# Mamba scan loop: the second state sum of each pair of half blocks moves behind TensorE's other pieces

**Profiler page.** The page is one execution under the profiler, slowest core; times in us unless marked ns, Lnnn a source line. Parts: engine busy times, 40 slices in busy tenths (PEclk is TensorE's granted clock), DMA queues, the critical chain, the costliest instruction groups (busy, mean ns, idle before and its releaser), DMA issues. The chain is left out here.

```text
span 1241.5 us, 17333 instructions; the slowest of 8 cores (1228.8 to 1241.5 us)
## 1 busy us (share of the span) xinstructions
PE 1005.3 (81%) x6750; PEld 743.4 (60%) x6750; DVE 944.2 (76%) x932; ACT 669.1 (54%) x1095; POOL 836.0 (67%) x481
## 2 busy tenths in 40 slices
PE   2335898999899989989998998999899965978224
PEld 0112675777677677757766776777588744946212
DVE  1894977997898779878977987897888915345786
ACT  2227557846864675587567657755975321312223
POOL 0245868987996888699779978987999911121610
PEclk8666899999999889999998999999999977987566
DMA  8106001301400130022003101300220008000000
GB/s 246 62 21 213 1 18 50 122 1 36 149 39 1 53 136 1 19 81 90 1 19 117 54 1 53 136 1 2 86 86 1 26 9 228 3 1 1 1 0 17
DMA packets 37905, 67.73 MB, mean 55 GB/s; under 512 B 21440, under 2 KB 28352, under 8 KB 32192
## 3 DMA queue, kind: packets, MB, share of 16 engines
q1 hardware_dynamic: 37824, 66.63, 16.6%
HBM read 61.12 MB, written 5.51 MB: 54 GB/s over the span
## 5 line engine op out<-in xcount | busy, mean ns | idle before, releaser
L872 POOL TENSOR_TENSOR m_h<-m_h,m_c_b 128x1024 f32<-128x1024 f32 x256 | 599.4, 2365 | 108.8 <-DVE m_h L964 108.8
L964 DVE TENSOR_TENSOR_SCAN m_h<-m_dA,m_bu 128x1024 f32<-128x1024 f32 x256 | 571.7, 2271 | 53.7 <-PE m_bu L455 33.4
L711 ACT ACTIVATE m_dA<-m_delta,m_a_neg 128x504 f32<-128x504 f32 x512 | 333.3, 708 | 50.8 <-DVE m_h L964 50.8
L455 PE MATMUL m_bu<-m_diag,m_duT 64*128 64x256 f32 x2048 | 276.5, 404 | 57.2 <-DVE m_h L964 57.1
L455 PEld LDWEIGHTS m_bu<-m_diag,m_duT 64*128 64x128 f32 x2048 | 188.3, 191 | 162.8 <-DVE m_h L964 93.2
L476 PE MATMUL m_y<-m_ident,m_h 128*128 128x128 f32 x2048 | 257.1, 280 | 1.2 <-POOL m_h L872 1.1
L476 PEld LDWEIGHTS m_y<-m_ident,m_h 128*128 128x128 f32 x2048 | 229.7, 144 | 35.0 <-issue 30.7
L893 POOL TENSOR_TENSOR m_diag<-m_ident,m_bT 128x1024 f32<-128x1024 f32 x32 | 61.5, 1921 | 18.1 <-ACT m_bT L755 18.1
L535 PE MATMUL m_bank_q<-m_w_in,m_xg 128*128 128x128 f32 x512 | 64.2, 280 | 0.0
L619 PE MATMUL m_bank_q<-m_w_out,m_sz 128*128 128x256 f32 x256 | 60.4, 380 | 1.6 <-DVE m_xtok L1022 0.9
L535 PEld LDWEIGHTS m_bank_q<-m_w_in,m_xg 128*128 128x128 f32 x512 | 61.3, 196 | 0.7 <-issue 0.7
(11 more groups left out here) (294 smaller groups left out, 1311.9 us busy)
## 6 DMA issues: line engine op xcount, KB each, us to landing
m_c_b<-c_scr SPq DMA_DIRECT2D x32, 1024.0 KB, 6.5
m_xg<-in_xT SPq DMA_DIRECT2D x32, 128.0 KB, 2.7
m_xtok<-in_x SPq DMA_DIRECT2D x8, 512.0 KB, 5.9
m_cg<-in_cT SPq DMA_DIRECT2D x8, 512.0 KB, 5.9
w_ternary<-m_c_b SPq DMA_DIRECT2D x2, 1024.0 KB, 3.9
t_w<-w_ternary SPq DMA_DIRECT2D x2, 1024.0 KB, 12.1
b_tern<-w_quantised SPq DMA_DIRECT2D x1, 1536.0 KB, 14.1
m_w_in<-in_w_in SPq DMA_DIRECT2D x1, 1024.0 KB, 7.3
```

What stands on the lines that cost most here:

```text
L455: last = nc.tensor.matmul(out, duT[rows, k % 3, tau, :], diag[rows, (4 * j + nq) % DIAG_RING, tau], start=True, stop=True)
L711: nc.scalar.activation(dA[:, block_no % DA_RING, :, n, :, 1:], by_tile(delta[:, k % DELTA_RING, :])[:, :, :, 1:], ACT.Exp, scale=a_neg[:, ...
L872: nc.gpsimd.tensor_tensor(h[:, s % H_RING], h[:, s % H_RING], c_b[:, nq].rearrange("p n (h b t) -> p h b n t", h=2, t=P)[:, half], ALU.mul ...
L964: nc.vector.tensor_tensor_scan(h[:, s % H_RING].rearrange("p b n t -> p (b n t)"), dA[:, block_no % DA_RING, half * 2:half * 2 + 2].rearra ...
```

**Old kernel.**

- median of 3 runs: 1247.02 us (1245.56 to 1353.17)
- profiled execution, its own time: 1243.31 us
- span of its slowest core: 1241.5 us
- PE busy: 1005.3 us, 81%
- PE weight loads busy: 743.4 us, 60%
- DVE busy: 944.2 us, 76%
- POOL busy: 836.0 us, 67%
- ACT busy: 669.1 us, 54%
- scans, L964: 571.7 us, 256 of 2271 ns
- multiplications by C, L872: 599.4 us, 256 of 2365 ns
- products, L455: 276.5 us, 2048 matmuls, 57.2 us idle ahead of them
- state sums, L476: 257.1 us, 2048 matmuls, 1.2 us idle ahead of them

**Reference program.**

```python
xz = jnp.einsum('bld,ed->bel', hidden_states, W_in)
x, z = jnp.split(xz, 2, axis=1)
xc = silu(causal_conv(x, conv_w) + conv_b)            # kernel size 4, by channel
dt, Bm, Cm = jnp.split(jnp.einsum('bdl,ed->ble', xc, W_x), ...)
delta = jax.nn.softplus(jnp.einsum('blr,dr->bdl', dt, W_dt) + b_dt)
def step(state, inp):                                  # 512 channels x 16 states
    d_t, b_t, c_t, u_t = inp
    dA = jnp.exp(d_t[..., None] * A)
    state = dA * state + (d_t * u_t)[..., None] * b_t[:, None, :]
    y_t = jnp.einsum('bdn,bn->bd', state, c_t)
    return (state, y_t)
...
y = ys.transpose(1, 2, 0) + D[None, :, None] * xc
out = jnp.einsum('bdl,ed->ble', y * silu(z), W_out) + b_out
```

**Patch.** TensorE's order in a pair was: the two products, the two state sums, the pieces of the even slot, the pieces of the odd slot. Now it is: the two products, the first state sum, the pieces of the even slot, the pieces of the odd slot, the second state sum. (`s` is odd at the second call, so `s - LAG` there is the same half block as `s - LAG + 1` was.) No operation is added or taken away, and no other engine's program is changed.

```diff
@@ -676,9 +676,8 @@
                             if 0 <= j < NG:
                                 bu_half(s)
                                 bu_half(s + 1)
-                            for gone in (s - LAG, s - LAG + 1):
-                                if 0 <= gone < SLOTS * NG:
-                                    sum_half(gone)
+                            if 0 <= s - LAG < SLOTS * NG:
+                                sum_half(s - LAG)
                         if 0 <= j < NG:
                             scan_piece(j, m, i)
                         if i >= 0:
@@ -687,6 +686,8 @@
                             if j == -1 and m == 12:
                                 pe.wait_ge(rest_in, 16 * 9)
                             pre_piece(g, m)
+                        if m % 2 == 1 and 0 <= s - LAG < SLOTS * NG:
+                            sum_half(s - LAG)
                         if j == -1:
                             scores_weight(m)
                             weights.pe(pe, nc, 2 * m)
```

**After the run.** New time over old: 0.9769, so faster.

The kernel takes 1216.99 us (median of 4 runs, 1215.38 to 1217.51) against 1246.29 us before: a ratio of 0.9769 (95% interval 0.9749 to 0.9788), 29 us or 2.3% faster. The forecast was 1231 us and 16 us; the time lies near the lower end of the stated range, and "faster by over 2%" had been given a chance of 0.25. Executions in which the cores of one die ran longer at a lower clock are left out of every ratio here, and where a profiled execution was such a one, the slots are read from the other die's cores.

A forecast was written before the change was run, and what follows sets the result against it. No engine was far ahead: TensorE fullest but waiting for scans, VectorE setting part of the pace and waiting for ScalarE. Gains of 24 us less 8 us at the gates gave net 16 us: 1231 us, range 1212 to 1251.

The forecast's parts named there:

- the pieces come about 0.98 us sooner: In each pair of the Mamba loop, a piece comes about 0.98 us sooner, as two state sums take 1.97 us.
- the convolution waits: VectorE's 19 waits for ScalarE ahead of the convolution average 1.03 us; 15 us of 19.6 were to go.
- the logarithm waits: VectorE's 14 waits ahead of the logarithm correction would give 14 us; half, 7 us, taken as ScalarE works almost without gap.
- eight groups: The convolution and logarithm gains were scaled from the profiled 7.3 groups to eight, making 24 us.
- the two gains together: Gain from the convolution waits and the logarithm waits in the loop, 24 us for eight groups.
- the gates: At slots 10 and 18 the gate waits for the last second sum; loss about 1 us each group, 8 us.
- the stretch of slots 12 to 20: Slots of each group where TensorE runs without a gap; claimed to gain nothing.
- the ring of five: The later second sum delays no scan through this ring, as the next pair's product stands behind it in TensorE's order anyway.
- nothing is won from GpSimd: State sums hardly ever wait for GpSimd, so no gain was expected there.

**Why the kernel got faster, and where the prediction missed.**

A slot is one half block, a group 32 slots, and the engines work the slots in pairs. The main cause is that in the second half of a group, slots 20 to 30, the loop ran through a chain TensorE, ScalarE, VectorE, and the chain begins with TensorE's small pieces. One state sum fewer in front starts it 0.94 us sooner. In groups in which TensorE's clock did not fall, these slots became 1.93 us shorter, of 2.80 us by which a whole group did (111.2 to 108.4 us). With the new order in these slots alone, the kernel took 1221.16 us, 26 of the 29 us gained (interval 20 to 32), some 8 of them by TensorE's clock falling less often; in the other slots alone, it gained 7 us. Point by point:

- **That the pieces come about 0.98 us sooner, and that this shortens VectorE's waits for ScalarE: right.** In slot 20 the last piece came 0.94 us sooner after the scan. VectorE's wait for the first and third logarithm fell from 31.3 to 16.9 us over 234 half blocks, and that ahead of the convolution from 19.6 to 8.1 us.
- **That the convolution waits give 15 us: right in kind, but about half came.** Slots 0 and 4 lost 0.50 and 0.74 us, 1.24 us in each of groups 2 to 7, and slot 4 lost 0.87 us in the first group, 8 us in all. Slot 10, the third place with such a wait, gave nothing.
- **That the logarithm waits give only 7 us, as ScalarE works almost without a gap there: this is the step that failed.** Slots 20 to 30 lost 1.93 us in each group, an estimate of 13 to 14 us over the seven groups that have such waits. ScalarE was busy without a gap (for 7.97 of 8.00 us in a stretch of these slots), but the run of work began at a wait: it had stood 4.54 us for the last piece of pair 20 before it copied B. When the whole run starts 0.94 us sooner, its end does too. A second wait lay hidden behind the first: with pair 20 alone changed, slot 22 fell by 0.41 of 1.02 us, and ScalarE then stood 0.50 us for the C product of pair 22; with both pairs changed it fell by all of 1.02 us. The third logarithm, whose pieces are in pair 26, gained 0.85 us more in slot 26: VectorE's wait for it fell from 2.64 to 0.28 us.
- **That eight groups have these waits: wrong.** The 14 waits for a logarithm are two in each of seven groups, and there are no others in the loop: the last group has no group ahead and so none of the pieces. It grew, from 87.3 to 88.7 us. The forecast scaled its 22 us up to 24.
- **That the two gains together are 24 us: near, but by luck.** They came to about 22 us by these estimates, because the convolution was put too high by about as much as the logarithm was put too low.
- **That the gates cost 8 us: far too much.** The waits came as foretold (the gate of slot 18 stood 2.00 us for the state sum, 1.9 was forecast, 20.7 us in 15 waits in all). But around slots 10 to 20 TensorE sets the pace, and VectorE's scans wait for its products: a wait at the gate mostly took the place of a wait at the next scans. Slots 10, 12 and 14 sum to 21.57 us before and 21.58 after. With the old order put back at the gates of slots 10 and 18 the kernel took 1217.7 us, and a group without a fall of the clock 108.3 us instead of 108.4: the gates cost about 0.15 us in each group, 1 us in all. Slots 16 to 20 became longer by more than that, 0.46 us in each group, and with the old order at the gates 0.31 us of it stayed: 0.15 us in slot 20, which came too when the pair of slot 20 alone was changed (5.47 to 5.62 us), and the rest in slot 16, where the cause is open.
- **That the stretch of slots 12 to 20, where TensorE runs without a gap, gains nothing: right.** The 0.43 us by which slots 12 and 14 got shorter are those by which slot 10 got longer (0.44 us), and slots 16 to 20 got longer.
- **That no scan is held up through the ring of five, and nothing is won from GpSimd: right.** Scans waited 0.6 us for state sums; the idle time of TensorE ahead of the sums was 1.2 us before and 0.9 after.
- **TensorE's clock: left out of the sum.** The idle time ahead of the products of slots 26 and 30 (1.61 and 1.04 us, 1.50 and 1.04 us) was followed in many groups by 3.4 us at half clock. The 1.50 us were there only where the clock had already fallen around slot 26 (17 of 48 groups), and a second fall followed each time. With VectorE less late, TensorE stands idle less (1.61 us ahead of slot 26 became 0.59, the whole wait for scans fell from 48.6 to 29.2 us), no group had a second fall, and the stretches at half clock fell from 30.3 to 11.5 us on each core. Their price: groups 2 to 7 took 112.7 us on average before and 111.2 us where the clock did not fall, 109.2 and 108.3 us after. So the falls cost 9 us before and 5 us after in these six groups, for 23.0 and 11.1 us at half clock, about 0.4 us for each. The difference there is 4 us. For the 18.8 us less over the loop the same price makes an estimate of 7 to 8 us. That it is the idle time and not the change of order was seen when the old order was kept and the idle time filled with repeated matmuls: the stretches fell to 11.5 us too, and the kernel got 4 us faster in spite of 3.3 us more of TensorE's work in each group.

The sum, from the traces, as a mean over the cores: groups 2 to 7 lost 17 us by shorter slots (2.87 us each, the mean of the groups without a fall of the clock) and 4 us by fewer falls; the first group lost 4 us, by both; the last group grew by 1.4 us. That is the 24.2 us by which the loop got shorter (871.1 to 846.9 us). The mean span of the cores fell by 24.7 us and that of the slowest by 27.9 us: the cores lie closer together (5.8 us apart instead of 12.7), in line with fewer falls of the clock, which had struck some cores more than others, though no run isolated that.

For the clock's price, the Trainium skill's page "TensorE: Matmul & The Clock Gate" (Terms) gives the time at reduced clock times the share of pulses held back. By it the 18.8 us less at half clock are an estimate of 9 us. The traces give a little less, about 0.4 us for each us at half clock instead of 0.5, and that is what counts; that a part of a stretch falls where TensorE is not the one waited for would explain it, but no run shows it.

**What to carry to other kernels.**

An engine that is busy without a gap is not by that the bound: look at what it waited for just before its busy run began, as everything behind moves with that start. A new wait on an engine costs only if the same engine does not wait again soon after for a slower one; sum the time from anchor to anchor (here scan to scan) over several steps before it is booked as a loss. And where the busiest engine is TensorE, a series of idle times of 1 to 1.6 us in a busy loop can cost more than their length, as they can take its clock with them.

**What the runs showed of the hardware.**

TensorE's clock fell to half inside a loop in which the engine was busy about nine tenths of the time (112.75 of 120 us): after idle times of 1.61 and 1.04 us, or 1.50 and 1.04 us, each pair with about 1.14 us of matmuls between, and stayed there for 3.4 us at a time, sometimes 6.8 us. The 1.50 us at slot 30 stood only behind an earlier fall: in 17 of 48 groups before, the clock fell around slot 26, TensorE then stood idle for about 1.5 us ahead of the products of slot 30, and the clock fell again in all 17 (with the pair of slot 20 alone changed, in 14 of 17); in the other 31 groups that idle time was under 0.2 us and no second fall came. With the change 19 groups had a fall around slot 26, the idle time at slot 30 was about 0.64 us, and none had a second. It did not happen in every group (in 30 of 48 before, in 26 after, in 10 with the new order from slot 20 on), though up to the first fall the groups had the same work and almost the same idle times. Shorter idle times did not end it: with the change, it also came in groups with 0.59 and 1.04 us in slot 26 and 1.05 and 1.04 us in slot 28. A matmul group of eight products took 1.92 us in such a stretch against 1.14 us.
